# Where the output product stands in the slots with three projected tiles

## The edit

In the slots with three tiles that have a slot before them, TensorE takes the output product of the slot before between the second and the third tile. The call at its old place, behind the scan, is left out there. Everything else stays in its order, and the other engines' programs are unchanged. Slots of the last step have no tiles, and those of the prologue no slot before.

```diff
                 if sl.next:
                     prepare(sl.at(1))
+                out_mid = sl.prev and len(sl.tiles()) == 3
                 if not input_late:
-                    project(sl, sl.tiles()[1:])
+                    project(sl, sl.tiles()[1:2] if out_mid else sl.tiles()[1:])
+                if out_mid:
+                    out_project(sl.at(-1))
+                    project(sl, sl.tiles()[2:])
                 first_stages(sl, {"turn": turn_input, "logits": dt_logits, "turn_dt": turn_dt, "sums": running_sums,
                                   "turn_sums": turn_sums})
                 if sl.cur:
@@ -666,7 +670,7 @@
                         out_project(sl.at(-1), between)
                     else:
                         for stage in (out_project, sum_squares) if input_late or sl.k == 2 or sl.q0 >= LAST else (sum_squares, out_project):
-                            if stage is out_project or sl.k % 2 == 0:
+                            if (stage is out_project and not out_mid) or (stage is sum_squares and sl.k % 2 == 0):
                                 stage(sl.at(-1))
```

## The computation

```python
proj = hidden_states @ in_proj_w.T                       # 512 -> 18560 columns
gate, xBC, dt = jnp.split(proj, [INTER, INTER + CONV_DIM], axis=-1)
conv = depthwise_conv4(xBC) + conv_b
xBC = silu(conv)
x, Bm, Cm = jnp.split(xBC, [INTER, INTER + NG * SS], axis=-1)
y = _ssd(x, Bm, Cm, D, dt, dt_bias)                      # chunks of 128 tokens, 128 heads of 64
yg = y * silu(gate)
rstd = rsqrt(mean(square(yg by group)) + EPS)            # 8 groups of 1024 columns
out = (yg * rstd) * norm_w @ out_proj_w.T
x = x + out
x = x + (_layernorm(x) @ sign) * softplus(scale)
```

## Baseline

| | before |
|---|---|
| median of 3 runs | 1646.25 us (1646.16 to 1646.5) |
| profiled execution: time, span | 1646.42 us, 1644.6 us |
| PE busy | 1611.1 us, 98% of the span |
| VectorE (DVE) busy | 1372.5 us, 83% |
| ScalarE (ACT) busy | 1189.9 us, 72% |
| GpSimd (POOL) busy | 1060.1 us, 64% |
| mean granted TensorE clock | 0.995 |
| chain that ended last | PE 92%, DVE 3%, ACT 2%, issue 2%, POOL 1% |

### One profiled run, no edit

How to read it: one execution, slowest core, us unless ns; L and a number is a source line. 1 busy time by engine, 2 the same in 40 slices (tenths; PEclk the granted TensorE clock), 3 DMA queues, 4 the chain that set the end, 5 groups by cost and what they waited for, 6 DMA issues and landing times.

```text
span 1644.6 us, 28739 instructions
## 1 busy us (share of the span) xinstructions
PE 1611.1 (98%) x9824; PEld 1281.9 (78%) x9824; DVE 1372.5 (83%) x1970; ACT 1189.9 (72%) x2343; POOL 1060.1 (64%) x1051
## 2 busy tenths in 40 slices
PE   6999999999999999999999999999999999999989
PEld 5777777787777878777787777878778787777767
DVE  6779696988969798795987969799796978969797
ACT  4676868677686867867677686877868777686863
POOL 3366675667667576674767667576675657667573
PEclk9999999999999999999999999999999999999989
DMA  4743423434333243433333233243433334342321
GB/s 136 206 129 109 134 87 106 135 105 136 96 121 120 93 136 98 135 116 124 136 105 131 100 114 125 94 131 102 137 115 97 114 104 142 109 137 86 127 78 39
DMA packets 105744, 191.09 MB, mean 116 GB/s; under 512 B 28673, under 2 KB 32129, under 8 KB 105345
## 3 DMA queue, kind: packets, MB, share of 16 engines
q1 hardware_dynamic: 105600, 189.26, 35.7%
HBM read 183.45 MB, written 5.77 MB: 115 GB/s over the span
## 4 chain that ended last, share of the span: by engine, by line
PE 92%; DVE 3%; ACT 2%; issue 2%; POOL 1%; DMA 0%; SPq 0%; DVEq 0%; ACTq 0%; POOLq 0%
PE proj_ps L465 47%; PE out_ps L465 21%; PE y_ps L594 8%; PE st_ps L607 6%; PE y_ps L599 5%; PE xT_ps L570 3%; PE xT_ps L557 1%; PE misc_ps L577 1%; DVE olo L1193 1%; ACT seg L795 0%; PE misc_ps L576 0%; POOL wlo L905 0%; DMA acc<-in_x 0%; ACT whi L712 0%; ACT ohi L811 0%
## 5 line engine op out<-in xcount | busy, mean ns | idle before, releaser
L905 POOL TENSOR_TENSOR wlo<-wraw,whi 128x512 fp32r<-128x512 f32 x288 | 369.3, 1298 | 208.2 <-ACT whi L712 205.6
L465 PE MATMUL proj_ps<-hThi,whi 128*128 128x512 f32 x1152 | 466.1, 405 | 4.5 <-DVE bc L1147 3.0
L465 PE MATMUL proj_ps<-hThi,wlo 128*128 128x512 f32 x1152 | 451.1, 392 | 0.0
L465 PE MATMUL proj_ps<-hTlo,whi 128*128 128x512 f32 x1152 | 449.8, 390 | 0.0
L795 ACT ACTIVATE seg<-seg,dtcs 128x128 f32<-128x128 f32 x1024 | 314.4, 391 | 60.0 <-POOL seg L937 59.8
L965 POOL TENSOR_TENSOR sq<-ysq 128x256 f32<-128x256 f32 x128 | 124.8, 975 | 296.8 <-ACT ysq L776 296.8
L1147 DVE SCALAR_TENSOR_TENSOR xs<-proj_ps,par,xs 128x511 f32<-128x511 f32 (+2 forms) x384 | 286.4, 746 | 13.7 <-ACT xs L741 4.6
L465 PEld LDWEIGHTS proj_ps<-hThi,whi 128*128 128x128 f32 x1152 | 217.0, 188 | 51.0 <-POOL wlo L905 5.7
L465 PEld LDWEIGHTS proj_ps<-hThi,wlo 128*128 128x128 f32 x1152 | 216.7, 188 | 48.1
L465 PEld LDWEIGHTS proj_ps<-hTlo,whi 128*128 128x128 f32 x1152 | 217.3, 189 | 41.9 <-issue 0.7
L465 PE MATMUL out_ps<-ohi,yhi 128*128 128x512 f32 x512 | 232.1, 453 | 0.4 <-issue 0.4
(11 more groups left out here) (182 smaller groups left out, 2819.9 us busy)
## 6 DMA issues: line engine op xcount, KB each, us to landing
wraw<-in_w SPq DMA_DIRECT2D x288, 256.0 KB, 2.9
csb<-cs_scratch SPq DMA_DIRECT2D x128, 512.0 KB, 4.2
oraw<-in_ow SPq DMA_DIRECT2D x122, 256.0 KB, 2.8
out<-acc SPq DMA_DIRECT2D x7, 256.0 KB, 2.0
xs<-in_ow SPq DMA_DIRECT2D x6, 256.0 KB, 3.8
acc<-in_x SPq DMA_DIRECT2D x4, 256.0 KB, 3.7
acc<-in_x SPq DMA_DIRECT2D x1, 1024.0 KB, 7.3
hT_scratch<-ohi SPq DMA_DIRECT2D x1, 1024.0 KB, 5.0
```

The source lines that it names most:

```text
L465: last = pe.matmul(out, a(kt), m(kt), start=start and kt == 0 and i == 0, stop=stop and kt == n_k - 1 and i == 2)
L905: pool.tensor_tensor(wlo[:, j % RING], wraw[:, j % RING], whi[:, j % RING].bitcast(F32), ALU.subtract).then_inc(w_lo, 1)
```

## Timing with the edit

Slower: a run takes 2.2% more time than it did.

The changed kernel is slower: 1683.86 us (median; 1679.37 to 1686.04) against 1646.22 us, a ratio of 1.0225, 95% interval 1.0204 to 1.0246. The profiled execution took 1684.09 us with a span of 1682.3 us, 37.7 us longer than the span before.

What follows compares the result with a forecast made beforehand. The prediction took TensorE to bound the kernel in the steady steps. Its terms, 14 x 0.1 + 0.9 = 2.3 us lost at the output bank, gave 1648.5 us (no change by 0.2%), range 1645 to 1655.

Steps and rivals of the forecast that it cites:

- That nothing could be gained: Steady steps: no matmul is removed and TensorE's chain shows no idle time to gain; faster given 0.10.
- That the product's own inputs would be in time: Slot 5: 0.1 us lost in 14 steps, 0.9 us after the second input's load; slot 6: no wait.
- That only the inputs' deadlines move: Slots 5 and 6 of fifteen steps: the move adds earlier deadlines for the output product's inputs, 2.3 us in all.
- That a chain of TensorE alone means slack elsewhere: Steady steps, 620 to 740 us: the chain of waits is TensorE pieces alone, so TensorE bounds the kernel.
- The way named for a slower end: Output bank: VectorE's emptying slips half a microsecond every step, TensorE stands 15 x 0.5 us, 1654 us; slower given 0.33.

## Afterwards

### Why the prediction was wrong

**The main cause.** Nearly all of the 37.6 us come by way of ScalarE: with the output product ahead of the third tile in slot 6, the gated y of that slot is ready about 2.6 us later, and ScalarE stands (waits idle) 1.87 us for it at the start of slot 7. ScalarE's work from there to the next step's weight split (it copies the high part of a weight tile, GpSimd then takes the low part) had no slack, so TensorE stands 1.91 us at the first tile of thirteen of the steps. With the move in slot 6 alone the kernel took 1681.3 us; with both moves but ScalarE's stand filled by a SiLU that it had to do later anyway, it took 1649.8 us.

**That nothing could be gained.** No run speaks against it. The prediction said that TensorE was the chain and a moved product saves nothing; with the move in slot 5 alone, the kernel took 1647.5 us against 1646.2 us before.

**That the product's own inputs would be in time.** Right, at a smaller cost than reckoned. In slot 6 the product began 1.4 us behind its last input. In slot 5, 0.1 us in each of fourteen steps and 0.9 us in the step in which the second input is loaded had been reckoned for the emptying of the output bank, 2.3 us in all. The trace has 0.8 us in that step, 0.4 us in the first one and nothing in the others, 1.2 us in all.

**That only the inputs' deadlines move.** This is the step that failed. The prediction asked when the moved product finds its inputs, and said "so I expect no wait" of slot 6. For the product itself that came true. But the prediction put nothing down for what is pushed back: the third tile and the scan behind it start one product (2.76 us) later, and so does everything that lives on that scan. The gate of slot 6 ended 11.4 us ahead of the next step's first tile before the change, and after it 8.8 us ahead of the place where that tile would have begun without its wait: a push of 2.6 us. Before, y was ready 0.7 us before ScalarE took it (gated at 656.42 us, taken at 657.14 us). A push of 2.6 us less 0.7 us is 1.9 us; the trace has 1.87.

**That a chain of TensorE alone means slack elsewhere.** The prediction read a chain of waits with nothing but TensorE in it, and put down no cost for a delay of the others. The trace before showed otherwise, on another engine row: the weight load of the step's first tile carried "[0.33 <-POOL wlo L905]" at 667.81 us, a wait of 0.33 us for GpSimd's part of the weight split, while the matmul beside it carried no wait. Two chains of the same length met there, and the view follows only one. Lengthening ScalarE's by two more squares, with no move at all, cost 21.2 us.

**The way named for a slower end.** It was the late emptying of the output bank, half a microsecond in fifteen steps, 1654 us. The end was slower, by another way.

**Sum of what was measured.** In the profiled span, 37.7 us longer: 24.3 us more are spent on the wait for the weight split (24.8 against 0.5); 2.0 us more at the state product of the step where the second input is loaded (4.2 against 2.2); 1.2 us at the output bank; 6.5 us in four steps at the lower clock (101.12 to 101.17 us a step against 99.52, 1.6 us each). That is 34.0 us; a step without the lower clock is 99.52 - 97.50 = 2.02 us longer with a stand of 1.91 us, which adds 1.4 us over thirteen. Some 2 us are not assigned.

**What did not settle at the first try.** When only the first weight tile was copied early, 12.7 us came back and TensorE waited 1.06 us for the square sums instead: GpSimd's rows have the split of the second tile, which still hung on ScalarE, ahead of its squares. So the cause is the late end of ScalarE's chain, not the one wait that showed it.

In the Trainium skill, the page Perfetto Trace Analysis (Identifying the Most-Contended Engine) says to optimize the engine with the highest occupancy first, and to judge TensorE by the busy share of its weight loads, or by its share of the peak, instead of that of its matmuls. In the profile before, the weight loads were busy 78% of the span, VectorE 83% and ScalarE 72%, while the chain that ended last was 92% TensorE. The loss came by way of ScalarE, which no busy share showed: which wait ends last at one point of the step decided.

### What to carry to other kernels

A swap in the queue of the engine that bounds the kernel has two sides: when the piece that comes forward finds its inputs, and who lives on the pieces that go back. For the second, follow each consumer of the delayed result to the next point where the bound engine waits for it, and count the pauses on the way; an engine that is 72% busy over the span can have none in that stretch. Rows of the weight loads, or of any engine that runs ahead of the bound one, can show a tie that the chain of waits hides, as the 0.33 us of the weight load did here.

### What the runs showed of the hardware

TensorE's clock fell after some waits and not after others that look alike. After a wait of 1.91 us the matmuls of a tile ran at a start-to-start time of 0.43 us instead of 0.23 for part of the tile in 4 of 13 steps, with a granted clock of 0.78 and then 0.65 in the stretches around (the lower level is 1.2 GHz, the higher 2.4), and that cost 1.6 us a step; after waits of 1.18 us, in the kernel with no move and two more squares on ScalarE, no step showed it. The times spread with the clock: four runs of the changed kernel took 1679.37 us at a mean granted clock of 0.992, 1683.63 and 1684.09 at 0.990, and 1686.04 at 0.987. In the Trainium skill, the page TensorE: Matmul & The Clock Gate (What's actually happening) says that a gate sets the clock by how busy the array has been recently; that it fell after the longer waits and not after the shorter ones agrees with it.

A switch of ScalarE's function table took 1.28 us, with the next activation 0.02 us behind it (load at 1386.68 us, SiLU at 1387.98 us). In the Trainium skill, the page ScalarE: Activation LUTs (What ACT_TABLE_LOAD costs) gives about 1283 ns for the load, which agrees, and about 1380 ns more for a drain, which this trace does not show: the decays ended at 1386.67 us, 0.01 us before the load, and here the measurement decides.
